# One pipeline of eight chunks for the feed-forward and the query, key and value projections, with the raw weights fetched during the mix

## The edit

`binarized`, `phase_ffn` and `phase_qkv` are replaced by one phase, `phase_ffn_qkv`, without hardware loop: all engines run a Python-written pipeline of twelve iterations t. In iteration t chunk t is normalised and turned for the feed-forward, chunk t-1 goes up, t-2 down, t-3 is normalised, turned and projected, and t-4's pieces are finished and stored. The tiles `nf`, `nq`, `fT`, `qT`, `o`, `full`, `piece` have one buffer; `g` keeps two. The up groups, the projections and the turning of the weights share one ring of four PSUM banks `pF`; down and values share `pO`. Both norms are `RootNorm`, with the root on POOL. The big tile `hT` now exists from the start; `phase_mix` puts its own `hT`, `kv` and `sr` into it, and SP fetches raw w1 and w2 into the first 4096 columns, where `kv` was, once the last `yc` is done.

```diff
@@ phase_mix @@
-        hT = r.sb("hT", [P, B, KD, CH + 1])
+        spare = S["hT"][:].rearrange("p a b t -> p (a b t)")
+        n_kv, n_sr = 2 * 2 * KD * CH, 2 * KD * CH
+        kv = spare[:, 0:n_kv].rearrange("p (b n q t) -> p b n q t", b=2, n=2, q=KD)
...
-        kv = r.sb("kv", [P, 2, 2, KD, CH])
-        sr = r.sb("sr", [P, 2, KD, CH])
...
                         sp.dma_start(xres[:], x_d[s, i]).then_inc(res_in, 16)
+                    if t == NK + 2:
+                        sp.wait_ge(y_ready, NK)
+                        for w_raw, name, k in zip(S["wraw"], ("w1", "w2"), (KH, KD)):
+                            sp.dma_start(w_raw.rearrange("p (k m) -> p k m", k=k), blocks(ins[name])).then_inc(S["raw_in"], 16)
@@ phase_ffn_qkv, in place of binarized, phase_ffn, phase_qkv @@
+            def _(sp):
+                early.issue(sp)
+                for t in range(LAST):
+                    if live(t - 4):
+                        k = t - 4
+                        i, s = chunk(k)
+                        sp.wait_ge(p3_ready, k + 1)
...
+            def _(pe):
+                def turn_q(k):
+                    pe.wait_ge(nq_ready, k + 1)
+                    pe.wait_ge(fT_ready, min(k + 3, NK))
...
+                    transposes(pe, pT, nq, ident[:]).then_inc(turned_q, 1)
...
+                turn_weights(0)
+                for t in range(LAST):
+                    if t == 3:
+                        early.wait(pe)
+                    if live(t - 1):
+                        for n in range(HALF):
+                            up(t - 1, n)
+                    if live(t - 3):
+                        turn_q(t - 3)
+                    if live(t - 1):
+                        for n in range(HALF, KH):
+                            up(t - 1, n)
+                    if live(t - 2):
+                        down(t - 2)
+                    if live(t):
+                        turn_f(t)
+                    if t == 0:
+                        turn_weights(1)
+                    if live(t - 3):
+                        project(t - 3)
+                        values(t - 3)
...
+            def _(act):
+                def split(k):
+                    if k:
+                        act.wait_ge(p3_ready, k)
+                        act.wait_ge(stored, 16 * 6 * k)
...
+                act.wait_ge(S["raw_in"], 32)
+                for n in range(2):
+                    act.activation(sgn[:, n], wraw[n], ACT.Sign).then_inc(signed, 1)
+                turned_weights(0)
...
+                for t in range(LAST):
+                    if live(t - 1):
+                        gelu(t - 1, 0)
+                    if live(t - 3):
...
+                        turned(t - 3, turned_q, qT, 1, qT_ready)
+                    if live(t - 1):
+                        gelu(t - 1, 1)
+                    if live(t - 4):
+                        act.wait_ge(r1_ready, t - 3)
+                        act.activation(piece[:, 1], full_qk[:], ACT.Copy).then_inc(p2_ready, 1)
+                    if live(t):
+                        turned(t, turned_f, fT, 0, fT_ready)
...
+                    if live(t - 3):
+                        split(t - 3)
+            def _(pool):
...
+                for t in range(LAST):
+                    if live(t - 3):
+                        qn.root(pool, t - 2)
+                    if live(t):
+                        fn.root(pool, t + 1)
+            def _(dve):
...
+                binarize(0)
...
+                for t in range(LAST):
+                    if live(t - 4):
+                        dve.wait_ge(p1_ready, t - 3)
+                        dve.tensor_tensor(full_qk[:], full_qk[:], piece[:, 0], ALU.subtract).then_inc(r1_ready, 1)
+                    if live(t - 3):
+                        norm(t - 3, qn, nq, turned_q, nq_ready)
+                    if live(t):
+                        norm(t, fn, nf, turned_f, nf_ready)
+                    if t == 0:
+                        binarize(1)
+                    if live(t - 4):
+                        dve.wait_ge(p2_ready, t - 3)
+                        dve.tensor_tensor(piece[:, 2], full_qk[:], piece[:, 1], ALU.subtract).then_inc(p3_ready, 1)
+                    if live(t - 2):
+                        residual(t - 2)
+                    if live(t - 3):
+                        value_rows(t - 3)
```

More of the change, by code:

```diff
@@ L792, in _ @@
                         gated(t - 4)
[L796 to L810 removed]
+HA, DA = 16, 16
@@ L815, in _ @@
                 early.issue(sp)
+                for t in range(LAST):
+                    if live(t - 4):
+                        k = t - 4
+                        i, s = chunk(k)
+                        sp.wait_ge(p3_ready, k + 1)
+                        for n in range(3):
+                            for m in range(2):
+                                sp.dma_start(S["qk"][m, n, 2 * s:2 * s + 2, :, i * CH:(i + 1) * CH].rearrange("m p t -> p m t"),
+                                             piece[:, n, 2 * m:2 * m + 2]).then_inc(stored, 16)
@@ L817, in _ @@
             @block.scalar
             def _(act):
[L819 to L828 removed]
+                used = [0]
@@ new lines, in slot, with turned_weights @@
+                def slot():
+                    u = used[0]
+                    act.wait_ge(ring_full, u + 1)
+                    used[0] += 1
+                    return pF[:, u % 4]
+                def turned_weights(n):
+                    for q in range(len(parts[n]) // 4):
+                        src = slot()
+                        a, k = parts[n][4 * q]
+                        out = w1T[:, a, k * P:(k + 4) * P] if n == 0 else flat(w2T[:, a:a + 2])
+                        act.activation(out, src, ACT.Copy).then_inc(ring_free, 1)
+                    act.drain().then_inc((w1_ready, w2_ready)[n], 1)
@@ new lines, in gelu, with turned @@
+                def gelu(k, half):
+                    if half == 0 and k >= 2:
+                        act.wait_ge(back_done, k - 1)
+                    for n in range(HALF * half, HALF * half + HALF):
+                        act.activation(g[:, k % 2, n], slot(), ACT.Gelu, bias=b1[:, n:n + 1]).then_inc(ring_free, 1)
+                    if half:
+                        act.drain().then_inc(g_ready, 1)
+                def turned(k, done, out, layer, out_ready):
+                    s = chunk(k)[1]
+                    act.wait_ge(done, k + 1)
+                    for q in range(KD):
+                        last = act.activation(out[:, q], pT[:, q], ACT.Identity,
+                                              scale=cols[:, layer, 1, q, s:s + 1], bias=cols[:, layer, 0, q, s:s + 1])
+                    last.then_inc(out_ready, 1)
@@ new lines, in split @@
+                def split(k):
+                    if k:
+                        act.wait_ge(p3_ready, k)
+                        act.wait_ge(stored, 16 * 6 * k)
+                    for m in range(4):
+                        scale = 0.25 if m < 2 else 1.0
+                        src = slot()
+                        act.activation(full_qk[:, m], src, ACT.Identity, scale=scale, bias=bqk[:, m // 2, m % 2:m % 2 + 1])
+                        act.activation(piece[:, 0, m], src, ACT.Identity, scale=scale,
+                                       bias=bqk[:, m // 2, m % 2:m % 2 + 1]).then_inc(ring_free, 1)
+                    act.drain().then_inc(p1_ready, 1)
@@ L839, in _ @@
                     for j in range(k):
[L840 to L841 removed]
+                        last = dve.scalar_tensor_tensor(sg[:, j], sg[:, j], al[n][:, j:j + 1], w[:, j], ALU.mult, ALU.subtract)
                     c.link(last)
[L843 removed]
@@ L1099, in _, with value_rows @@
+                def value_rows(k):
+                    i, s = chunk(k)
+                    dve.wait_ge(v_done, k + 1)
+                    for m in range(KD):
+                        last = dve.tensor_tensor(V[:, 2 * s + m, i * CT:(i + 1) * CT], pO[:, :, m * P:(m + 1) * P],
+                                                 row4(bv[:, m * P:(m + 1) * P]), ALU.add)
+                    last.then_inc(v_read, 1)
+                dve.wait_ge(S["raw_in"], 32)
+                binarize(0)
                 early.wait(dve)
@@ L2594, in two_layers @@
         square = [P, KD, D]
+        S["hT"] = sb("hT", [P, KD, B, T + 1])
+        whole = S["hT"][:].rearrange("p a b t -> p (a b t)")
+        S["V"] = whole[:, 0:NT * D].rearrange("p (i t n) -> p i t n", i=4, t=TT)
+        S["wraw"] = [whole[:, n * KH * D:(n + 1) * KH * D] for n in range(2)]
+        S["raw_in"] = ctx.enter_context(nc.semaphore("raw_in"))
         with Early(nc, "cmw", {
```

430 lines of the change are left out of this document (142 added, 288 removed).

## What the kernel has to compute

```
# layer 0, second sublayer
h = _layernorm(x) * (1 + cb) + sb
bw1 = alpha1 * sign(w1); bw2 = alpha2 * sign(w2)   # alpha: mean of |w| along a row
h = gelu(einsum('bsd,hd->bsh', h, bw1) + b1)       # 256 -> 1024
x = x + gb * (einsum('bsh,dh->bsd', h, bw2) + b2)  # 1024 -> 256
# layer 1, attention, 16 heads of 16
h = _layernorm(x) * (1 + ca) + sa
q, k, v = h @ wq + bq, h @ wk + bk, h @ wv + bv
```

## Baseline

| | us |
|---|---|
| median of 3 runs | 2805.77 |
| lowest and highest | 2803.81, 2810.28 |
| the profiled execution, its own time | 2812.24 |
| its span, first to last instruction | 2810.4 |
| from the first DMA issue after the mix to the attention's first | 620.37 to 1076.04 |

### Its profile

How to read it: one execution, slowest core, us unless ns; L and a number is a source line. 1 busy time by engine, 2 the same in 40 slices (tenths; PEclk the granted TensorE clock), 3 DMA queues, 4 the chain that set the end, 5 groups by cost and what they waited for, 6 DMA issues and landing times. The chain is left out here.

```text
span 2810.4 us, 47470 instructions
## 1 busy us (share of the span) xinstructions
PE 2295.2 (82%) x14317; PEld 1240.1 (44%) x14317; DVE 1683.8 (60%) x3710; ACT 1347.5 (48%) x2972; POOL 192.7 (7%) x339
## 2 busy tenths in 40 slices
PE   5669999875999774999999999999944477888878
PEld 2235556553666440343334433434333245555545
DVE  4788887613222445788877878878358344563323
ACT  2345654433222340467666666666722255555535
POOL 0111010000000001000000000000010000006300
PEclk7889999987999895799999999999977799999979
DMA  3000000010000023110101101000010000001000
GB/s 114 15 23 16 16 8 8 15 38 15 0 0 0 31 104 106 35 36 25 36 25 31 37 19 36 25 25 2 2 40 0 31 9 9 8 8 32 16 31 8
DMA packets 82298, 72.69 MB, mean 26 GB/s; under 512 B 21542, under 2 KB 79455, under 8 KB 82054
## 3 DMA queue, kind: packets, MB, share of 16 engines
q1 hardware_dynamic: 75142, 65.80, 7.6%
q0 software_dynamic: 3648, 2.15, 0.4%
q10 hardware_dynamic: 3264, 1.77, 0.3%
HBM read 50.05 MB, written 25.79 MB: 27 GB/s over the span
## 5 line engine op out<-in xcount | busy, mean ns | idle before, releaser
L1388 DVE TENSOR_REDUCE att_mx<-att_MX 128x1 f32<-128x512 f32 (+3 forms) x1280 | 704.5, 604 | 143.9 <-DVEq L1386 115.1
L1375 ACT ACTIVATE att_Pr<-att_ST 128x512 f32<-128x512 f32 (+3 forms) x1280 | 581.3, 542 | 303.2 <-ACTq L1374 288.9
L1257 PE MATMUL att_MX<-att_K,att_Q 48*128 48x512 bf16 (+3 forms) x1280 | 346.7, 362 | 78.4 <-PEq L1256 68.1
L1281 PE MATMUL att_ST<-att_Q,att_K 51*128 51x512 bf16 (+7 forms) x2560 | 338.8, 348 | 9.2 <-PEq L1279 7.7
L1301 PE MATMUL att_OV<-att_Pr,att_Vg 128*32 128x512 f32 (+3 forms) x2560 | 305.5, 550 | 0.1
L1257 PEld LDWEIGHTS att_MX<-att_K,att_Q 48*128 48x128 bf16 x1280 | 99.5, 94 | 392.7 <-issue 373.7
L1281 PEld LDWEIGHTS att_ST<-att_Q,att_K 51*128 51x128 bf16 (+1 forms) x2560 | 140.2, 94 | 92.9 <-issue 45.4
L500 PE MATMUL mix_pF<-mix_xm,cmw_Wfk 128*128 128x512 f32 x256 | 120.2, 621 | 20.8 <-ACT mix_kf L562 10.6
L926 PE MATMUL ffn_pF<-ffn_fT,ffn_w1T 128*128 128x512 f32 x256 | 118.2, 619 | 17.8 <-PEq L924 17.8
L518 PE MATMUL mix_pO<-cmw_Wfv,mix_kf 128*128 128x256 f32 x512 | 112.1, 380 | 2.5 <-ACT mix_sg L571 2.5
L965 DVE TENSOR_TENSOR ffn_o<-ffn_pO,ffn_b 128x256 f32<-128x256 f32 x32 | 13.6, 424 | 164.9 <-DVEq L964 164.9
(11 more groups left out here) (329 smaller groups left out, 3563.6 us busy)
## 6 DMA issues: line engine op xcount, KB each, us to landing
qk_pieces<-qkv_piece SPq DMA_DIRECT2D x48, 256.0 KB, 2.6
att_Q<-qk_pieces SPq DMA_DIRECT2D x384, 32.0 KB, 1.8
att_K<-qk_pieces SPq DMA_DIRECT2D x336, 32.0 KB, 1.8
mix_xin<-in_x SPq DMA_DIRECT2D x8, 512.0 KB
mix_xres<-in_x SPq DMA_DIRECT2D x8, 512.0 KB, 3.7
out<-x SPq DMA_DIRECT2D x8, 512.0 KB, 2.9
mod_wmod<-in_L_wmod SPq DMA_DIRECT2D x2, 1536.0 KB, 8.3
ffw_w<-in_w SPq DMA_DIRECT2D x2, 1024.0 KB, 6.9
```

The lines of the kernel that those rows point to most:

```text
L1257: mm = pe.matmul(MX[:, (u[0] + half) % 3, 0:cols], Q[k, 0, mxg[1], c, p, rr * P:(rr + 1) * P], K[k, 0, mxg[1], w, p, 0:cols], start=True, ...
L1281: mm = pe.matmul(ST[:, 2 * p + half, r0:], K[k, part, eg[1], n // CT, p, n % CT * P:(n % CT + 1) * P], Q[k, part, eg[1], c, p, r0:], start ...
L1375: act.activation(Pr[:, e % 2, 2 * half + p, r0:], ST[:, 2 * p + half, r0:], ACT.Exp).then_inc(p_ready, 1)
L1388: return dve.tensor_reduce(mx[:, c % 2, half, p, rr, w:w + 1], MX[:, (u[0] - 1) % 3, 0:cols], AX.X, ALU.max)
```

## Forecast, written ahead of the run

The feed-forward was taken as bound by PE, the projections as full on no engine. Attention 56.6 us earlier took the profiled 2812.24 to 2755.6; less the 6.5 it lay above the median, 2749, range 2735 to 2774.

## Timing with the edit

Change in run time: -2.3%.

| | before, us | changed, us |
|---|---|---|
| median of 4 runs each | 2806.43 | 2743.37 |
| lowest and highest | 2803.81, 2810.28 | 2740.89, 2745.01 |
| the profiled execution, and its span | 2812.24, 2810.4 | 2743.18, 2741.5 |
| from the first DMA issue of the new phase to the attention's first | 620.37 to 1076.04 | 619.74 to 1012.67 |

The changed kernel is **faster**: 0.9773 of the time before, 95% interval 0.9757 to 0.979, or 63.1 us between the medians. The forecast was 2749, in a range of 2735 to 2774.

What follows compares the result with a forecast made beforehand.

Steps and rivals of the forecast that it cites:

- Prologue: Weights and first norm ahead of up(0): with the raw fetch in the mix, up(0) starts at 645.1, 22.7 us earlier.
- rival 5: Raw fetch not early, SP standing at another wait until the mix ends: 8 us come back, 2757; chance 3%.
- up(0): First feed-forward up groups on PE, with turning work ahead of them: 15.0 us, between 13.8 and 16.1.
- The stall at `turn_q`: PE in full iterations from t=4: DVE's order takes 8.7 us against PE's 6.9, stall 1.8, iterations 41.5.
- t=9 and t=10: Last two iterations, without up: DVE's 8.7 us bare in each, plus 2.7 for half clock at t=9, ending at 976.2.
- Stores and tail: Last iteration: ACT's split waits for chunk 6's six stores, 6.7 us; then a tail of 15, attention at 1019.4.
- The roots on POOL: Sixteen roots move from ACT to POOL: DVE, idle, waits 1.53 us at each; beside DVE's scans 1.4 dearer.
- The clock: PE clock near 1.00 from 694 to 940: the 1.8 us stall is nearer a 2.52 pause that lost none.
- rival 1: PE's clock falls at each of five stalls, 1.7 us each, +8.5 in all: 2757.5; chance 17%.
- The cover of the projections: Full iterations: ACT's 17 us and DVE's 15.5 per chunk both lie under PE's 39.7.
- Rivals 2 to 5: Rival 2: root blocked on POOL, 2759, 6%. Rival 3: DVE/ACT queues lengthen the chain, 2774, 10%. Also Rival 4, rival 5.
- Rival 4: Slower: single piece buffer, ACT's split waits for stores, PE stands in project; if stores took 21 us, 2819; chance 2%.

Runs made afterwards that it cites:

- late_fetch: The changed kernel with the raw weights fetched at the start of the new phase instead of in the mix: 2754.09 us.
- best: norm_first with two full and piece buffers, w2 turned behind up(0) and turn_f(1), and turn_f(2) ahead of down(0): 2705.85 us, ratio 0.9633 to the kernel before.
- norm_first: The changed kernel with DVE's projection norm an iteration sooner, behind the residual and ahead of the value rows: 2713.73 us, ratio 0.9671 to the kernel before.
- two_pieces: The changed kernel with a second buffer for full and piece, in the space of the signs: 2740.66 us.
- pad1: The changed kernel with one unread DVE maximum and a drain ahead of the projection norm in iterations 4 to 8: 2752.00 us.
- roots_act: The changed kernel with the norms' roots back on ACT as square roots, DVE taking the reciprocal: 2746.52 us, one run.
- serial: norm_first with the projections begun when the feed-forward has ended, ten iterations behind instead of three, in the same phase: 2781.49 us.
- serial_two: serial with two buffers for full and piece: 2749.17 us.
- pad2: The changed kernel with two unread DVE maxima and a drain ahead of the projection norm in iterations 4 to 8: 2760.80 us.

## Afterwards

### Why the prediction was right where it was, and what it mis-sized

The sign and the mechanism held; the forecast lay 5.6 us above the median. By position, the attention was forecast at 1019.4 and came at 1012.67, 6.7 us earlier. The terms missed nearly all to the same side, so the sum was not brought near by misses that cancel. Step by step:

- **Prologue.** The raw fetch was issued at 550.47, for some 551. 629.0 for the first ready weight, measured 628.29, of which 0.63 is the mix ending sooner; up(0) 645.1, measured 644.16, 0.9 too late. The 8 us that rival 5 gives the early raw fetch are 8.44 by `late_fetch`.
- **up(0)**, taken at 15.0 between 13.8 and 16.1, took 13.80 from start to start (644.16 to 657.96): 1.2 us too high. `late_fetch` with 14.76 and `best` with 15.73, counted alike, fill the rest of that range.
- **ACT's turn of `fT`**, 2.92 from transposes to `up`: 2.58 and 2.62, together 0.6 too high.
- **The stall at `turn_q`**, 1.8 in five iterations, as the distance of starts 8.7 less 6.9: counted alike 1.71 (739.08 - 730.50, less 6.87), of which the profile shows 1.55 as idle. Iterations of 41.38 for 41.5, together 0.6 too high. `norm_first` shows that DVE's order is its cause, as the prediction had it.
- **t=9 and t=10.** The bare 8.7 was 8.58 from start to start, 8.41 of it idle. The half clock behind it was over sooner than taken: 1.5 us in t=9 for 2.7 (`down` took 14.56). That size is in part chance: behind the same wait `down` took 14.60 in `two_pieces`, 15.05 in `late_fetch` and 16.12 in `pad1`, where the half clock cost 3.0. t=9 took 35.06 for 36.4, and the last first subtraction came 27.1 after its iteration began, for 28.2: 1.3 and 1.1 too high. (The terms as written, 23.1 and 4.92, add up to 28.0.)
- **Stores and tail.** The wait of ACT's split in the last iteration was there, 8.41, and in no other. It stood out by only 0.43, which `two_pieces` bears out with 0.35. The tail of 15 was 13.96, 1.0 too high. With the 0.9 of the prologue these terms are the 6.7 us.
- **The roots on POOL.** Fifteen of the sixteen norms waited 1.53 to 1.62 us for their root, for 1.53 forecast, with DVE idle; the third norm of the feed-forward waited for PE. The Trainium skill (SBUF — State Buffer, in its account of the two separate sides) says that of DVE and GpSimd the one that comes second to the shared port pair blocks; the trace agrees in so far as roots with DVE idle stayed short, and no run here put other work of DVE beside one of them. The prediction's "1.4 dearer" set POOL's own 2.95 against DVE's wait of 1.53; with DVE idle POOL's two instructions take 1.41 (942.17 to 943.58). What the prediction did not see is that ACT's root is shorter in this place (0.70 against 1.55 at `turn_q`). It priced the change of tables as removed cost, from the earlier trace rows; in `roots_act` four loads per full iteration came back and PE's stall did not grow.
- **The clock.** 1.00 through the full iterations, as forecast, but by less margin than argued. The prediction took a pause near 2.52 as free of cost; `pad1` lost clock at 2.31 in four of five. With a stall 0.8 us longer, as there, rival 1 would have held in most iterations. So the outcome was right and the reason given for it, nearness to one pause of 2.52, was not enough: that part is luck.
- **The cover of the projections.** "17 per chunk of ACT and 15.5 of DVE lie under 39.7 of PE" held. In `serial` and `serial_two` one sees what it covered.

Rivals 2 to 5 did not occur. Rival 4, the buffer, is real in another program: in `serial` ACT waited over 8 us a chunk for the same stores, and the second buffer is worth 31.4 us (1050.35 to 1018.30, start corrected). Here 39.7 us of PE lay over them. The remaining 5.5 us of the difference between the two spans lie behind the attention's start, in unchanged code, and the prediction had set the profiled execution 6.5 above its median; between the medians it is 63.1 us, near the 63.4 by position.

Open: what decides whether a pause between 1.6 and 3.5 us is followed by half clock. Before, three of 2.52 to 2.53 were not and those of 3.09 and 3.36 were; in `pad1` four of five of 2.31 were; in `best` one of 2.30 was not; in `serial` one of 3.44 was not.

### What to carry to other kernels

When two stages are merged because neither fills the engines, first ask for each instruction that stands ahead of a wait whether its own input was ready long before: here the place of one norm in DVE's order cost 26 us, beside the 63 that the whole change gave. A buffer or a stall that is hidden is hidden by something in particular; price both again once that is gone (0.35 us became 4.3). And compare a merge with the serial form after its own seams and buffers are repaired, since most of the gain may be theirs.

### What the runs showed of the hardware that was not expected

- Short pauses of PE cost clock as well: in the place ahead of `turn_q`, those of 1.55 us cost none in five of five; 2.31 was followed by half clock in four of five (some 1.7 us more each, as 829.32 with 8.73 for 7.03); 2.92 and 4.12 to 4.49 in five of five each. Three of 2.52 and 2.53 in the kernel before cost none, nor did one of 3.44 in `serial`. So equal pauses do not cost equally, and a longer one can cost less.
- In `roots_act` ACT's table load ran while ACT waited for the input of the instruction behind it (load at 732.25, root at 739.70), and that root on ACT (0.30 us, DVE waiting 0.44) beats one on POOL (DVE waiting 1.61). In the kernel before the load came behind the wait (721.14), and DVE waited 1.84. The load back to gelu's table, 1.28 us in front of the gelus, was hidden only because PE did not wait for them.
- The half clock around up(0) falls differently from execution to execution: in the change the first transposes took 1.97 and up(0) 13.96; in `pad2`, with the same instructions up to there, they took 1.10 and up(0) 14.67.
- The same code behind the attention's start took 1719.8 to 1734.4 us, over a dozen profiles. Differences of a few us are better read from the position of an event than from the total.
